# Reordering one batch's attention and two batches' norms ahead of the expert loop of an attention and mixture-of-experts kernel

## The chip, the cores and the metric

The kernel runs on one core of a Trainium2 chip. The metric is the device time of one execution in microseconds (us), the median of several runs. The profile is of one further execution of the same program; its times count from the first instruction on the core.

## The reference

Four batches of 512 tokens with 128 features go through a cross-attention (77 keys for each batch) and then a mixture of 8 experts of which each token takes 2. Cut to what matters:

```python
def attn(query, key, value):
    q, k, v = query @ Wq.T + bq, key @ Wk.T + bk, value @ Wv.T + bv
    return softmax(q @ k.T) @ v

def ffn(x):                                   # x: tokens x 128
    probs = softmax(x @ router_w.T)           # 8 experts
    topk_w, sel = top_k(probs, 2)
    combine = (one_hot(sel, 8) * topk_w[..., None]).sum(axis=1)
    h = einsum('td,eid->tei', x, w1)
    y = h[..., 256:] * silu(h[..., :256])
    return einsum('tei,ehi,te->th', y, w2, combine)

x = x + attn(layernorm(x), ctx, ctx)
x = x + ffn(layernorm(x))
```

## The kernel before, in words

All four batches (B = 4, each of J = 4 blocks of 128 tokens) are attended first; each token's normalised row is then written twice into a table in device memory, x_sorted, at places sorted by expert (the scatters, one indirect DMA for each block and choice). After that a loop takes the sorted rows 128 at a time. A tile of rows has one expert; there are 39 tiles, in 20 pairs. The tiles come in three groups. Group 0 (pairs 0 to 3) holds tiles that are surely full once batches 0 and 1 are placed, group 1 (pairs 4 to 7) those that are full once batch 2 is placed, group 2 (pairs 8 to 19) the rest, and it includes tiles that end in padding.

Each engine runs its own list in the order in which it is written out by hand, and engines wait for one another by semaphores. Nothing is planned by a scheduler.

**GpSimd (POOL), lines 443 to 497.** `second_norm(b)` makes 1/sqrt(var + eps) for a batch with an add and a power, each over a [128, 4] tile. `scatter(b, c)` issues four indirect DMAs (line 468). The order is: norm 0, scatter(0,0), norm 1, scatter(0,1), scatter(1,0), scatter(1,1), norm 2, norm 3, then the scatters of batches 2 and 3, then the sending back of the loop's results (line 476).

**VectorE (DVE), lines 971 to 1045.** `attend(b)` adds the attention to x, `second_stats(b)` makes mean and variance (lines 743 and 746), `select(b)` picks the experts, `place(b)` gives every row its place, `norm_bias(b)` (line 748) makes -mean/std for ScalarE, `split_w1(e)` (line 883) makes the low part of one expert's weights, `full_tiles(g)` and `tile_rows` (lines 816 and 778) work out which rows the tiles of a group hold, `move_tables(g)` (line 810) copies that table where the queues and TensorE can read it, `fill_rows` (line 854) makes the addresses of the padding.

**TensorE (PE), lines 1194 to 1254.** `transpose_attn(b)`, `weigh_values(b)`, `count(b)` are a batch's part; `transpose_tables(g)` (line 1176) turns a table column into a row; `keep_busy(10)` (line 1187) runs ten matmuls that nobody reads. In the loop, TensorE does for q the `expand` of pair q (three matmuls for a tile, lines 1150 to 1153), then `transpose_rows(q + 1)` (line 1138, which waits for the pair's two loads), `transpose_y(q - 1)` and `contract(q - 2)`.

**ScalarE (ACT), lines 599 to 639.** After `move_eT(3)` come `normalise(2)`, `normalise(3)` (line 549, four activations each) and a Silu that loads the loop's function table (line 628); then the loop's work, beginning with `round_x(0)` (line 582).

**The load queue (SP), lines 382 to 394.** For each group it waits for the table and for the scatters of the group's last batches (for group 0 those of batches 0 and 1, for group 1 those of batch 2, for group 2 those of batch 3 and all padding), then issues its loads one by one (line 349), reading each address from a table. After group 0's eight loads it issues four writes of padding (line 339), and one more behind each pair of group 1:

```python
                for q in range(PFIRST[g], PFIRST[g] + NPAIR[g]):
                    load_pair(q)
                    if g == 1:
                        fill_pads(E - NPAIR[1] + q - PFIRST[1], 1)
                if g == 0:
                    fill_pads(0, E - NPAIR[1])
```

Of the kernel before, what the change touches and what calls it, by code (L numbers as in the profile page):

```python
# [5 lines left out]
def xattn_moe_kernel(  # L6
# [22 lines left out]
    ALU = mybir.AluOpType  # L29
# [64 lines left out]
    with ctx, nc.allow_low_precision(reason="sums of whole numbers below 2**24, kept as integers"):  # L94
        def sb(name, shape, dt=fp32):
            return ctx.enter_context(nc.sbuf_tensor(name, shape, dt))
# [30 lines left out]
        ones_b = sb("ones_b", [P, P], bf16)  # L127
        before_f = sb("before_f", [P, P])
        before_b = sb("before_b", [P, P], bf16)
        half_neg = sb("half_neg", [P, J])  # L130
        zeros = sb("zeros", [P, NSPARE * W])
        iota_e = sb("iota_e", [P, E])
        tile_no = sb("tile_no", [P, 1])
# [269 lines left out]
        @block.gpsimd  # L403
        def _(pool):
            nc.gpsimd.memset(ident[:], 0.0).then_inc(s_ident0, 1)
            nc.gpsimd.memset(half_neg[:], -0.5).then_inc(s_half, 1)
            nc.gpsimd.memset(before_f[:], 1.0).then_inc(s_before0, 1)
            pool.wait_ge(s_ident0, 1)
            nc.gpsimd.affine_select(out=ident[:], in_=ident[:], compare_op=ALU.not_equal, fill=1.0, base=0,
                                    pattern=[[-1, P]], channel_multiplier=1).then_inc(s_ident, 1)  # L410
            pool.wait_ge(s_before0, 1)
            nc.gpsimd.affine_select(out=before_f[:], in_=before_f[:], compare_op=ALU.is_gt, fill=0.0, base=0,
                                    pattern=[[1, P]], channel_multiplier=-1).then_inc(s_before1, 1)
            nc.gpsimd.memset(v[:, :, XW:XV], 1.0).then_inc(s_vones, 1)
            nc.gpsimd.memset(under[:], 1.0).then_inc(s_under0, 1)
            nc.gpsimd.memset(ones_b[:], 1.0).then_inc(s_onesb, 1)
            nc.gpsimd.memset(pick[:], 0.0).then_inc(s_pad, 1)
            nc.gpsimd.memset(zeros[:], 0.0).then_inc(s_zeros0, 1)
            nc.gpsimd.memset(jumps[:], 1.0).then_inc(s_weight0, 1)
            pool.wait_ge(s_zeros0, 1)  # L420
            nc.gpsimd.memset(zeros[:].bitcast(i32).rearrange("p (n w) -> p n w", w=W)[:, :, D:W], NOWHERE
                             ).then_inc(s_zeros, 1)
            pool.wait_ge(s_under0, 1)
            nc.gpsimd.affine_select(out=under[:], in_=under[:], compare_op=ALU.is_gt, fill=0.0, base=0,
                                    pattern=[[1, SEG], [-1, SEG]], channel_multiplier=0).then_inc(s_under, 1)
            pool.wait_ge(s_weight0, 1)
            nc.gpsimd.memset(jumps[:, G - 1, 1, :].rearrange("p (h e) -> p h e", e=E)[:, :, E - 1:E], 1.0 - E
                             ).then_inc(s_weight, 1)
            nc.gpsimd.iota(iota_e[:], pattern=[[1, E]], base=0, channel_multiplier=0,
                           allow_small_or_imprecise_dtypes=True)  # L430
            nc.gpsimd.iota(row0[:, 0, :], pattern=[[CAP, E]], base=0, channel_multiplier=0,
                           allow_small_or_imprecise_dtypes=True)
            nc.gpsimd.iota(row0_127[:], pattern=[[CAP, E]], base=1 - P, channel_multiplier=0,
                           allow_small_or_imprecise_dtypes=True)
            nc.gpsimd.iota(tile_no[:], pattern=[[0, 1]], base=0, channel_multiplier=1,
                           allow_small_or_imprecise_dtypes=True)
            nc.gpsimd.iota(tile_row[:], pattern=[[0, 1]], base=0, channel_multiplier=P,
                           allow_small_or_imprecise_dtypes=True).then_inc(s_iota, 1)
            nc.gpsimd.iota(xn2[:].bitcast(i32)[:, :, :, D].rearrange("p (b j) c -> p b j c", j=J),
                           pattern=[[2 * J * P, B], [2, J], [1, 2]], base=0, channel_multiplier=2 * J  # L440
                           ).then_inc(s_homes, 1)

            def first_norm(b):
                r = slice(b * J, (b + 1) * J)
                pool.wait_ge(s_mv, J * (b + 1))
                nc.gpsimd.tensor_scalar(veps[:, r], mv[:, r, 1], EPS, None, ALU.add).then_inc(s_veps, 1)
                pool.wait_ge(s_half, 1)
                pool.wait_ge(s_veps, b + 1)
                nc.gpsimd.tensor_tensor(rstd[:, r], veps[:, r], half_neg[:], ALU.pow).then_inc(s_rstd, 1)

            def second_norm(b):
                r = slice(b * J, (b + 1) * J)
                pool.wait_ge(s_mv2, J * (b + 1))
                nc.gpsimd.tensor_scalar(veps2[:, r], mv2[:, r, 1], EPS, None, ALU.add).then_inc(s_veps2, 1)
                pool.wait_ge(s_veps2, b + 1)
                nc.gpsimd.tensor_tensor(rstd2[:, r], veps2[:, r], half_neg[:], ALU.pow).then_inc(s_rstd2, 1)

            def scatter(b, c):

                pool.wait_ge(s_homes, 1)  # L460
                pool.wait_ge(s_slots, b + 1)
                for j in range(J):
                    if b == 0:
                        pool.wait_ge(s_xn_v, j + 1)
                    else:
                        pool.wait_ge(s_xn_a, (b - 1) * J + j + 1)
                    i = c * J + j
                    nc.gpsimd.indirect_dma_start(  # L468
                        out=x_sorted, out_offset=bass.IndirectOffsetOnAxis(ap=slots[:, b, i:i + 1], axis=0),
                        in_=xn2[:, b * J + j, c, :], in_offset=None,  # L470
                        bounds_check=ROWS - 1).then_inc(s_scat[b], 16)

            def send_back(q):
                pool.wait_ge(s_ob, q + 1)
                for i in range(len(tiles_of(q))):
                    nc.gpsimd.indirect_dma_start(  # L476
                        out=y_tok, out_offset=bass.IndirectOffsetOnAxis(ap=xt[:, q % NX, i, D:W].bitcast(u32), axis=0),
                        in_=ob[:, q % NOB, i, :], in_offset=None,
                        bounds_check=2 * N * P - 1, oob_is_err=False).then_inc(s_back[q % NOB], 16)

            first_norm(0)
            first_norm(1)
            first_norm(2)
            first_norm(3)
            second_norm(0)
            scatter(0, 0)
            second_norm(1)
            scatter(0, 1)
            scatter(1, 0)
            scatter(1, 1)  # L490
            second_norm(2)
            second_norm(3)
            for b in range(2, B):
                scatter(b, 0)
                scatter(b, 1)
            for q in range(PAIRS):
                send_back(q)
# [152 lines left out]
        def _(dve):  # L650
# [94 lines left out]
                    dve.wait_ge(s_st2, n + 1)  # L745
                    nc.vector.bn_aggr(mv2[:, n, :], st2[:, n, :]).then_inc(s_mv2, 1)

            def norm_bias(b):
                r = slice(b * J, (b + 1) * J)
                dve.wait_ge(s_rstd2, b + 1)  # L750
                nc.vector.scalar_tensor_tensor(out=nbias2[:, r], in0=mv2[:, r, 0], scalar=-1.0, in1=rstd2[:, r],  # L751
                                               op0=ALU.mult, op1=ALU.mult).then_inc(s_nb2, 1)

            def normalise(b):
                dve.wait_ge(s_rstd2, b + 1)
# [54 lines left out]
            def move_tables(g):  # L810
                n = NT[g]
                dve.wait_ge(s_tab_ps, g + 1)
                nc.vector.tensor_copy(tab[:, g, :, 0:n], tab_of(g).rearrange("p (c n) -> p c n", c=2)
                                      ).then_inc(s_tab, 1)
# [64 lines left out]
            def split_w1(e):  # L879
                dve.wait_ge(s_w1[e // W_PACK], 16)  # L880
                dve.wait_ge(s_w1hi, e + 1)
                at = e * 4 * F
                nc.vector.tensor_tensor(w1[:, at + 2 * F:at + 4 * F], w1_raw[:, e, :],  # L883
                                        w1[:, at:at + 2 * F].bitcast(fp32), ALU.subtract).then_inc(s_w1lo, 1)
# [110 lines left out]
            split_w1(0)  # L995
            split_w1(1)
            place(1)
            norm_bias(1)
            attend(2)
            second_stats(2)  # L1000
            select(2)
# [2 lines left out]
            place(2)  # L1004
            full_tiles(0)
            split_w1(2)
            move_tables(0)
            split_w1(3)
            attend(3)
            second_stats(3)  # L1010
            select(3)
            split_w1(4)
            split_w1(5)
            place(3)
            fill_rows()
            norm_bias(2)
            full_tiles(1)
            split_w1(6)
            split_w1(7)
            norm_bias(3)  # L1020

            split_x(0)
            move_tables(1)
# [25 lines left out]
        def _(pe):  # L1049
# [166 lines left out]
            count(1)  # L1216
            weigh_values(2)
            count(2)
            transpose_tables(0)
            transpose_attn(3)  # L1220
            weigh_values(3)
            count(3)
            keep_busy(10)
# [71 lines left out]
```

## Time and profile before

| | us |
|---|---|
| median of 3 runs | 142.17 |
| lowest and highest run | 140.96, 142.18 |
| the profiled execution, its own time | 141.41 |
| its span, first to last instruction | 139.7 |

Of the span, TensorE is busy for 93.4 us, VectorE for 87.5, GpSimd for 84.8 and ScalarE for 60.7. The mean granted clock of TensorE is 0.837 of full speed. In rows of the timeline, the first number is the start, the second the length, both in us; "x8" is the number of merged instructions, and the bracket is the engine's idle time before them with what ended it. PE is a matmul, PEld a weight load, SPq an issue of the load queue. PEclk is 1.00 at 2.4 GHz and 0.50 at 1.2 GHz.

### The profile page before, as it was taken

The numbers are of one execution on the slowest core, as the hardware profiler recorded it, in microseconds if no ns is written. First come the engines' busy times: TensorE is split into PE (matmuls) and PEld (weight loads), VectorE is DVE, ScalarE is ACT, GpSimd is POOL, SyncE is SP. The second block draws the span as 40 slices with busy tenths as digits, with TensorE's granted clock in tenths as the row PEclk, the third lists the DMA queues.
The fourth block names the chain that finished last, engine by engine and source line by source line (L and its number), as shares of the span: only waits on it lengthen the run. The fifth ranks groups of instructions, "written<-read, shape, count | busy, mean of one in ns | idle before, by whom it ended". The sixth has DMA issues, their size and how long they took to land. (4 is left out here: it accounts for less than half of the span.)

```text
span 139.7 us, 2773 instructions
## 1 busy us (share of the span) xinstructions
PE 93.4 (67%) x552; PEld 75.1 (54%) x552; DVE 87.5 (63%) x365; ACT 60.7 (43%) x147; POOL 84.8 (61%) x111
## 2 busy tenths in 40 slices
PE   1599960961171841867999979999989999950000
PEld 1599950851060310645878858888768778840000
DVE  6566999989838990277465435475945455428722
ACT  4223781642310239245555535555455555512430
POOL 8336433887777867777877663665555556777200
PEclk9999997555555586599999999999999999998555
DMA  2899990101111134332453233433332110078352
GB/s 62 232 297 352 409 386 31 61 19 59 59 54 40 36 68 126 113 97 78 120 122 100 79 100 78 113 97 95 99 92 57 60 41 17 25 260 278 117 216 75
DMA packets 14569, 16.83 MB, mean 121 GB/s; under 512 B 2423, under 2 KB 11208, under 8 KB 14424
## 3 DMA queue, kind: packets, MB, share of 16 engines
q1 hardware_dynamic: 11992, 11.90, 28.1%
q0 software_dynamic: 2272, 4.22, 9.3%
q10 hardware_dynamic: 288, 0.52, 1.0%
q8 instruction: 6, 0.10, 0.3%
q14 instruction: 11, 0.09, 0.2%
HBM read 10.38 MB, written 6.71 MB: 122 GB/s over the span
## 5 line engine op out<-in xcount | busy, mean ns | idle before, releaser
L476 POOL DMA_INDIRECT y_tok<-ob,xt x39 | 38.0, 975 | 22.2 <-DVE ob L968 14.2
L468 POOL DMA_INDIRECT x_sorted<-xn,slots x32 | 31.8, 993 | 12.3 <-issue 8.4
L960 DVE TENSOR_TENSOR y<-bank,sg 128x256 f32<-128x256 f32 x39 | 16.4, 424 | 17.9 <-ACT sg L589 17.2
L589 ACT ACTIVATE sg<-bank 128x256 f32<-128x256 f32 x39 | 15.0, 384 | 27.6 <-PE bank L1153 27.6
L1171 PE MATMUL bank<-w,yT 128*128 x156 | 20.9, 277 | 1.3 <-DVE ob L968 0.7
L1150 PE MATMUL bank<-w,xhT 128*128 x39 | 17.8, 455 | 4.3 <-ACT xhT L582 3.9
L1171 PEld LDWEIGHTS bank<-w,yT 128*128 128x128 f32 x156 | 19.0, 192 | 1.8 <-issue 1.8
L1153 PE MATMUL bank<-w,xlT 128*128 x39 | 15.9, 407 | 0.0
L1151 PE MATMUL bank<-w,xhT 128*128 x39 | 15.9, 407 | 0.0
L968 DVE COPY ob<-bank 128x256 f32<-128x256 f32 (+1 forms) x20 | 8.4, 418 | 10.7 <-PE bank L1171 10.7
L596 ACT ACTIVATE yT<-bank 128x512 f32<-128x512 f32 (+1 forms) x20 | 11.7, 586 | 1.4 <-PE bank L1162 0.5
L953 DVE TENSOR_TENSOR xlT<-bank,xhT 128x256 fp32r<-128x256 f32 (+1 forms) x20 | 8.3, 416 | 6.3 <-ACT xhT L582 5.9
L549 ACT ACTIVATE xn<-x,nbias,rstd 128x256 f32<-128x256 f32 x12 | 6.2, 590 | 13.4 <-DVE nbias L751 13.4
L1162 PE MATMUL bank<-ident,y 128*128 128x128 f32 x78 | 11.8, 273 | 0.0
L1138 PE MATMUL bank<-ident,xt 128*128 128x128 f32 x39 | 8.3, 293 | 5.2 <-DVE w L883 2.1
L1150 PEld LDWEIGHTS bank<-w,xhT 128*128 128x128 f32 x39 | 7.6, 195 | 6.2 <-issue 5.3
L1138 PEld LDWEIGHTS bank<-ident,xt 128*128 128x128 f32 x39 | 4.3, 145 | 12.2 <-issue 11.9
L1162 PEld LDWEIGHTS bank<-ident,y 128*128 128x128 f32 x78 | 9.1, 142 | 0.2
L582 ACT ACTIVATE xhT<-bank 128x256 fp32r<-128x256 f32 (+1 forms) x20 | 7.5, 377 | 3.5 <-PE bank L1138 2.9
L1153 PEld LDWEIGHTS bank<-w,xlT 128*128 128x128 f32 x39 | 7.6, 196 | 2.0 <-DVE xlT L953 0.2
L1151 PEld LDWEIGHTS bank<-w,xhT 128*128 128x128 f32 x39 | 7.7, 197 | 0.8
L1116 PE MATMUL bank<-v,eT 77*128 77x137 f32 x32 | 6.9, 378 | 1.7 <-issue 1.7
(154 smaller groups left out, 152.8 us busy)
## 6 DMA issues: line engine op xcount, KB each, us to landing
xt<-x_sorted SPq DMA_DIRECT2D x39, 64.5 KB, 1.9
w_raw<-w_cols SPq DMA_DIRECT2D x4, 512.0 KB, 8.4
w_raw<-y_tok SPq DMA_DIRECT2D x3, 512.0 KB, 5.4
x<-x_rows SPq DMA_DIRECT2D x4, 256.0 KB, 6.4
xT<-x_cols SPq DMA_DIRECT2D x4, 256.0 KB, 6.7
w<-w_cols SPq DMA_DIRECT2D x1, 1024.0 KB, 11.5
out<-res SPq DMA_DIRECT2D x3, 256.0 KB, 3.2
y_tok<-ob,xt POOLq DMA_INDIRECT x39, 2.3
```

The costliest lines, as they stand in the source:

```text
L468: nc.gpsimd.indirect_dma_start(out=x_sorted, out_offset=bass.IndirectOffsetOnAxis(ap=slots[:, b, i:i + 1], axis=0), in_=xn2[:, b * J + j, ...
L476: nc.gpsimd.indirect_dma_start(out=y_tok, out_offset=bass.IndirectOffsetOnAxis(ap=xt[:, q % NX, i, D:W].bitcast(u32), axis=0), in_=ob[:, q ...
L589: nc.scalar.activation(sg[:, k % NSG, :], h_ps[k % 2][:, 0:F], ACT.Silu).then_inc(s_sg, 1)
L596: nc.scalar.activation(yT[:, q % 2, 0:n, :], yT_ps[:, 0:n * F].rearrange("p (n f) -> p n f", n=n), ACT.Copy).then_inc(s_yT, 1)
L960: nc.vector.tensor_tensor(y[:, k % NY, :], h_ps[k % 2][:, F:2 * F], sg[:, k % NSG, :], ALU.mult).then_inc(s_y, 1)
L968: nc.vector.tensor_copy(ob[:, q % NOB, 0:n, :], o_ps[:, 0:n * D].rearrange("p (n d) -> p n d", n=n)).then_inc(s_ob, 1)
L1138: last = nc.tensor.transpose(xT_ps[:, i * P:(i + 1) * P], xt[:, q % NX, i, 0:D], ident[:])
L1150: nc.tensor.matmul(o, high, w_high, start=True, stop=False)
L1151: nc.tensor.matmul(o, high, w_low, start=False, stop=False)
L1153: nc.tensor.matmul(o, low, w_high, start=False, stop=True).then_inc(s_h, 1)
L1162: last = nc.tensor.transpose(yT_ps[:, at:at + P], y[:, k % NY, c * P:(c + 1) * P], ident[:])
L1171: last = nc.tensor.matmul(o_ps[:, i * D:(i + 1) * D], yT[:, q % 2, i, c * P:(c + 1) * P], w2[:, bass.ds(experts[k] * (2 * D) + c * D, D)], ...
```

## The change

It does five things. On TensorE, `transpose_attn(3)` goes ahead of `transpose_tables(0)`. On VectorE, `split_w1(3)` goes ahead of `move_tables(0)`, so `attend(3)` follows `move_tables(0)` at once. On GpSimd, the norms of batches 2 and 3 become one (an add and a power over [128, 8]), and stand between the second and the third scatter of `scatter(1, 1)` in place of behind the fourth. On VectorE, one `norm_bias(2, 4)` stands ahead of `place(3)` in place of two, and `split_w1(6)` and `split_w1(7)` go ahead of `full_tiles(1)`. The constant tile of the power's exponent is twice as wide.

```diff
-        half_neg = sb("half_neg", [P, J])
+        half_neg = sb("half_neg", [P, 2 * J])
...
-            def second_norm(b):
-                r = slice(b * J, (b + 1) * J)
-                pool.wait_ge(s_mv2, J * (b + 1))
-                nc.gpsimd.tensor_scalar(veps2[:, r], mv2[:, r, 1], EPS, None, ALU.add).then_inc(s_veps2, 1)
-                pool.wait_ge(s_veps2, b + 1)
-                nc.gpsimd.tensor_tensor(rstd2[:, r], veps2[:, r], half_neg[:], ALU.pow).then_inc(s_rstd2, 1)
-
-            def scatter(b, c):
+            def second_norm(b, z):
+
+                r = slice(b * J, z * J)
+                pool.wait_ge(s_mv2, J * z)
+                nc.gpsimd.tensor_scalar(veps2[:, r], mv2[:, r, 1], EPS, None, ALU.add).then_inc(s_veps2, z - b)
+                pool.wait_ge(s_veps2, z)
+                nc.gpsimd.tensor_tensor(rstd2[:, r], veps2[:, r], half_neg[:, 0:(z - b) * J], ALU.pow
+                                        ).then_inc(s_rstd2, z - b)
+
+            def scatter(b, c, blocks=range(J)):
...
-                for j in range(J):
+                for j in blocks:
...
-            scatter(1, 1)
-            second_norm(2)
-            second_norm(3)
+            scatter(1, 1, range(0, J // 2))
+            second_norm(2, 4)
+            scatter(1, 1, range(J // 2, J))
...
-            def norm_bias(b):
-                r = slice(b * J, (b + 1) * J)
-                dve.wait_ge(s_rstd2, b + 1)
+            def norm_bias(b, z):
+
+                r = slice(b * J, z * J)
+                dve.wait_ge(s_rstd2, z)
...
             full_tiles(0)
             split_w1(2)
+            split_w1(3)
             move_tables(0)
-            split_w1(3)
             attend(3)
             second_stats(3)
             select(3)
             split_w1(4)
             split_w1(5)
+            norm_bias(2, 4)
             place(3)
             fill_rows()
-            norm_bias(2)
-            full_tiles(1)
             split_w1(6)
             split_w1(7)
-            norm_bias(3)
+            full_tiles(1)
...
+            transpose_attn(3)
             transpose_tables(0)
-            transpose_attn(3)
             weigh_values(3)
```

## Rows read from the trace of the kernel before

**Rows 1.** Windows: five engines' busy us (instructions), PEclk, DMA share, GB/s.

```profile
20.00:22.00 2.00, 0.73 (x13) 0.46 (x12) 1.78 (x9) 0.53 (x2) 0.64 (x1) 1.00 0.45 183
22.00:24.00 2.00, 0.00 (x0) 0.00 (x0) 1.97 (x8) 0.20 (x1) 1.15 (x1) 0.61 0.01 5
...
53.00:54.00 1.00, 0.11 (x1) 0.00 (x0) 0.00 (x0) 1.00 (x4) 0.70 (x2) 0.59 0.55 130
...
60.00:122.00 62.00, 58.13 (x370) 47.48 (x370) 35.71 (x100) 32.49 (x76) 39.48 (x41) 1.00 0.31 82
```

**Rows 2.** Timeline of TensorE's matmuls, 48 to 86 us.

```profile
56.45 0.79 PE L1150 MATMUL bank<-w,xhT 128*128 x1 [3.35 <-ACT xhT L582]
...
59.18 0.63 PE L1138 MATMUL bank<-ident,xt 128*128 128x128 f32 x2
...
60.93 0.39 PE L1153 MATMUL bank<-w,xlT 128*128 x1
...
61.63 0.40 PE L1153 MATMUL bank<-w,xlT 128*128 x1
...
78.77 0.41 PE L1138 MATMUL bank<-ident,xt 128*128 128x128 f32 x2
...
82.82 0.41 PE L1138 MATMUL bank<-ident,xt 128*128 128x128 f32 x2 [0.90 <-DMA xt<-x_sorted]
```

**Rows 3.** Timeline of the load queue, 40 to 104 us.

```profile
47.48 8.08 SPq L349 DMA_DIRECT2D xt<-x_sorted  x8
56.35 4.16 SPq L339 DMA_DIRECT2D x_sorted<-zeros  x4
63.21 1.48 SPq L349 DMA_DIRECT2D xt<-x_sorted  x2
...
73.55 1.44 SPq L349 DMA_DIRECT2D xt<-x_sorted  x2
...
78.67 24.86 SPq L349 DMA_DIRECT2D xt<-x_sorted  x22
```

**Rows 4.** Waits of the load queue: us in total, times, longest.

```profile
SPq L388 <- DMA x_sorted<-xn,slots: 37.1, 2, 35.2
...
SPq L388 <- DMA x_sorted<-zeros: 1.6, 1, 1.6
```

**Rows 5.** Timeline of GpSimd, 0 to 72 us.

```profile
44.06 0.97 POOL L468 DMA_INDIRECT x_sorted<-xn,slots  x1 [0.30 <-issue]
45.05 0.25 POOL L454 TENSOR_SCALAR veps<-mv 128x4 f32<-128x4 f32 x1
45.38 1.04 POOL L456 TENSOR_TENSOR rstd<-veps,half_neg 128x4 f32<-128x4 f32 x1
46.42 0.77 POOL L454 TENSOR_SCALAR veps<-mv 128x4 f32<-128x4 f32 x1
...
49.40 1.11 POOL L468 DMA_INDIRECT x_sorted<-xn,slots  x1 [1.04 <-ACT xn L549]
...
58.60 0.97 POOL L468 DMA_INDIRECT x_sorted<-xn,slots  x1 [0.30 <-issue]
```

**Rows 6.** Timeline of all engines, 20 to 50 us: batch 3's attention.

```profile
38.05 0.17 PE L1184 MATMUL bank<-ident,row_col 8*1 8x8 f32 x1 [3.87 <-DVE row_col L807]
...
39.35 0.59 ACT L538 ACTIVATE eT<-bank 77x512 f32<-77x512 f32 x1 [3.19 <-PE bank L1105]
...
40.12 1.87 PEld L1116 LDWEIGHTS bank<-v,eT 77*128 77x128 f32 x8 [1.19 <-issue]
...
42.35 0.18 DVE L714 RECIPROCAL rsum<-bank 128x3 f32<-128x3 f32 x1 [2.67 <-PE bank L1116]
...
44.48 0.36 DVE L746 BATCH_NORM_AGGREGATE mv<-st 128x2 f32<-128x6 f32 x4
```

**Rows 7.** Timeline of all engines, 49.5 to 75 us: ScalarE ahead of the loop.

```profile
52.45 2.07 ACT L549 ACTIVATE xn<-x,nbias,rstd 128x256 f32<-128x256 f32 x4 [2.48 <-DVE nbias L751]
...
54.54 1.28 ACT L628 ACT_TABLE_LOAD   x1
```

More of the change, by code:

```diff
@@ L448, in first_norm @@
                 pool.wait_ge(s_veps, b + 1)
-                nc.gpsimd.tensor_tensor(rstd[:, r], veps[:, r], half_neg[:], ALU.pow).then_inc(s_rstd, 1)
-            def second_norm(b):
-                r = slice(b * J, (b + 1) * J)
-                pool.wait_ge(s_mv2, J * (b + 1))
-                nc.gpsimd.tensor_scalar(veps2[:, r], mv2[:, r, 1], EPS, None, ALU.add).then_inc(s_veps2, 1)
-                pool.wait_ge(s_veps2, b + 1)
-                nc.gpsimd.tensor_tensor(rstd2[:, r], veps2[:, r], half_neg[:], ALU.pow).then_inc(s_rstd2, 1)
-            def scatter(b, c):
+                nc.gpsimd.tensor_tensor(rstd[:, r], veps[:, r], half_neg[:, 0:J], ALU.pow).then_inc(s_rstd, 1)
+            def second_norm(b, z):
[6 more added lines that the diff above has]
+            def scatter(b, c, blocks=range(J)):
                 pool.wait_ge(s_homes, 1)
                 pool.wait_ge(s_slots, b + 1)
-                for j in range(J):
+                for j in blocks:
                     if b == 0:
@@ L484, in _ @@
             first_norm(3)
-            second_norm(0)
+            second_norm(0, 1)
             scatter(0, 0)
-            second_norm(1)
+            second_norm(1, 2)
             scatter(0, 1)
             scatter(1, 0)
-            scatter(1, 1)
-            second_norm(2)
-            second_norm(3)
+            scatter(1, 1, range(0, J // 2))
+            second_norm(2, 4)
+            scatter(1, 1, range(J // 2, J))
             for b in range(2, B):
@@ L746, in second_stats @@
                     nc.vector.bn_aggr(mv2[:, n, :], st2[:, n, :]).then_inc(s_mv2, 1)
-            def norm_bias(b):
-                r = slice(b * J, (b + 1) * J)
-                dve.wait_ge(s_rstd2, b + 1)
+            def norm_bias(b, z):
+                r = slice(b * J, z * J)
+                dve.wait_ge(s_rstd2, z)
                 nc.vector.scalar_tensor_tensor(out=nbias2[:, r], in0=mv2[:, r, 0], scalar=-1.0, in1=rstd2[:, r],
-                                               op0=ALU.mult, op1=ALU.mult).then_inc(s_nb2, 1)
+                                               op0=ALU.mult, op1=ALU.mult).then_inc(s_nb2, z - b)
             def normalise(b):
@@ L997, in _ @@
             place(1)
-            norm_bias(1)
+            norm_bias(1, 2)
             attend(2)
```

## The prediction

> **What bounds the kernel now.** I read the windows first. From 60 to 122 us TensorE is busy for 58.13 of 62 us at the full clock [rows 1]: the loop goes at TensorE's pace, about 3.2 us a pair (59.18 to 78.77 for six pairs is 3.27; the next step is 3.15 without its wait) [rows 2]. Whatever delays or advances pair 8 and later pairs goes to the end almost unchanged. The page's chain of waits names only the last store, so I looked for the wait that ends last ahead of pair 8. TensorE's timeline has it: the transposes of pair 8 wait 0.90 us for the load of their rows [rows 2]. That load is the first of group 2, at 78.67 on the load queue [rows 3]. So up to here the load queue sets the time, and TensorE has 0.9 us to spare.
>
> What sets the load queue? Its waits give two for scatters, 37.1 us in total, the longest 35.2, so the other is 1.9; and one of 1.6 us for the padding [rows 4]. The long one stands ahead of group 0: the last scatter of batch 1 starts at 44.06 [rows 5] and the first load at 47.48 [rows 3], 3.42 us later. Then eight loads and four writes of padding follow without a break, one in 1.1 to 1.3 us, the last issue starting at 60.15 (56.35 + 4.16 - 0.36) [rows 3]. Then comes the 1.9 us wait for batch 2's scatters, whose last starts at 58.60 [rows 5], and group 1 starts at 63.21. Behind it every issue is one after another (the 1.6 us wait for the last padding among them) until pair 8. The queue thus has two entries, batch 1's last scatter and batch 2's last scatter. The second decides now, and the first could come 1.9 us later before it decided.
>
> **The change part by part.** *Attention of batch 3, earlier.* ScalarE's last exponential of batch 3 ended at 36.16 (39.35 less its idle 3.19) [rows 6]. TensorE stood until 38.05 for VectorE's table, made the table's transposes and only then those of the attention. In the new order the attention's transposes go ahead: at most 1.13 us (38.22 to 39.35) behind 36.16, and the copy's 0.59 us, so by 37.9 at the latest, inside TensorE's wait for the table. The table goes at 38.05 as before, `weigh_values(3)` follows at 38.2 in place of 40.12, and `attend(3)` starts at 40.45 in place of 42.35. VectorE is ready: it was idle for 2.67 us ahead of 42.35, so from 39.68, and the two instructions that are swapped add no work [rows 6]. `move_tables(0)` gets 0.7 us later at most (its split goes first), which hides under the load queue's wait until 47 us. Variances of batch 3: 44.84 (44.48 + 0.36) becomes 42.95.
>
> *One norm inside scatter(1, 1).* POOL's second scatter of this call ends at 42.49 (45.03 less two of 0.97 + 0.30) [rows 5], so POOL stands idle some 0.5 us for the variances. The add starts at about 43.0 and the power at 43.3 (45.38 - 45.05 = 0.33 later). The trace has no power of 8 columns. Its 4 columns take 1.04 us, and the add over the same tile 0.25 [rows 5]. If all of it were a fixed cost, 8 columns took 1.04; if none were, 2.08; an add delayed beside a weight split took 0.77, some 0.5 more [rows 5], so the worst is 2.6. I put the 0.8 us between power and add on the four columns, 0.2 each: 0.25 + 8 x 0.2 = 1.85, ending at 45.15. Of this the Trainium skill speaks in "GPSIMD Engine Reference", section "Performance versus the Vector engine": an instruction there is a software loop over the elements of a partition. By that rule the time grows with the columns, while the bare row leaves 1.04 open; the rule gives the delay below, the other 0.8 us less of it.
>
> Two scatters still have to go: 45.15 + 0.30 + 1.11 + 0.30 puts the start of batch 1's last at 46.86, against 44.06: **2.8 us later** (2.0 with a power of 1.04, 3.6 with 2.6). Removed are two adds and two powers behind the fourth scatter and the 1.04 us wait at 49.40 for ScalarE [rows 5]. Batch 2's scatters then start at 48.1 and go at 1.27 us; the last starts at 57.0 against 58.60, **1.6 us earlier**.
>
> *The load queue.* Group 0 starts at 47.48 + 2.8 = 50.3. The run of twelve issues behind it moves along, so the queue is ready for group 1 at 61.3 + 2.8 = 64.1. Batch 2's rows, at 63.21 - 1.6 = 61.6, are no longer what it waits for. Group 1, the padding behind its pairs, and pair 8 come 64.1 - 63.2 = **0.9 us later**. This is where the gain of 1.6 us on POOL goes.
>
> *Loop start.* `norm_bias(2, 4)` is at 45.3, so ScalarE normalises in 2 x 2.07 us and loads its table in 1.28 [rows 7], done by about 51.3, ahead of pair 0's rows. VectorE's splits 6 and 7, needed by the first expand, now go ahead of `full_tiles(1)`. The first expand then waits for the loads at 50.3 only: with pair 8's 4.15 us from issue to transposes as the upper bound, and 1 to 1.5 us to the expand, it starts at 54.5 to 56 in place of 56.45 [rows 2]. None of these 0.5 to 2 us reaches the end, because pair 8 comes later, not earlier.
>
> *The wait at pair 8.* TensorE would arrive at 81.92 - (0.5 to 2), 79.9 to 81.4, and the rows at 83.7: 2.3 to 3.8 us of waiting, against 0.90. Part may fall on pairs 4 to 7, but from pair 7's load to pair 8's the queue takes 5.12 us (73.55 to 78.67) [rows 3], and TensorE 3.15 for a pair, so about 2.0 stay at pair 8. Does the granted clock survive this? The wait of 0.90 left it at 1.00 (60 to 122). In the window from 20 TensorE worked 0.73 of 2 us, nothing in the next, and the mean of 0.61 there says that it fell near 22.4, at most 1.7 us after the last matmul; it fell again near 53.2 [rows 1]. A wait of 2 to 3.8 us is beyond the one, so I expect a fall to 1.2 GHz. Its price: the six expands of pair 0, at the low level, took 2.73 us (0.455 each), the later ones 0.233 (60.93 to 61.63 for three) [rows 2]: 6 x 0.22 = **1.3 us** for a pair. It is 0 if the clock holds and some 2.6 if two pairs are caught. [...]
>
> **Sum.** From the profiled execution's own 141.41 us: + 0.9 (load queue) + 1.3 (clock) = 143.6. That execution lies 0.76 below the median of 142.17 and inside the three runs' spread, which I take as the uncertainty of the base.
>
> **The rivals.**
> - *The clock holds through the wait:* 141.41 + 0.9 = 142.3. For it: TensorE would still make pairs 4 to 7, and the wait may be spread over them. Against: the 2.0 us that stay.
> - *The power's time does not grow:* group 0 only 2.0 late, group 1 0.1 late: 141.5, or 142.8 with a fall.
> - *Batch 2's scatters stay the gate (faster):* if batch 1's last scatter is no more than 0.3 us later (1.9 of slack less 1.6), group 1 starts at 61.6 and everything behind goes 1.6 earlier: 139.8. The loop starts early enough. It needs the power hidden in POOL's 0.5 us of idling, or a queue that issues faster than 1.1 us; the rows show neither.
> - *The attention comes no earlier,* some wait keeping it where it was: POOL then holds batch 1's last scatter until variances at 44.84, starting it at about 48.8, 4.8 late, group 1 2.9 late: 144.3, with the fall 145.6. Against: the idle stretches of rows 6.
>
> **How the numbers follow.** Chances: forecast 0.50, clock holds 0.22, power does not grow 0.10, batch 2 the gate 0.12, attention no earlier 0.06. The range 141.0 to 144.8 leaves out the fast rival and part of the last one. One per cent, 1.4 us, is about what a measurement of this kernel can tell from no change. Slower by over 1%: the forecast's 0.50 less 0.05 where part of the low clock falls into the wait, and the last rival's, about 0.50 together. Within 1%: 0.22, 0.10 and that 0.05, rounded to 0.38. Faster by over 1%: 0.12.
>
> **What would show it.** Right: `weigh_values(3)` near 38.2; a power of about 1.85 us over 8 columns; batch 1's last scatter near 46.9; the first load near 50.3; no scatter wait ahead of group 1, which starts near 64; a wait at pair 8 of over 2 us, and a PEclk of 0.50 behind it. Wrong: a wait for scatters still ahead of group 1, pair 8's load before 78.7, or a clock of 1.00 all through the loop.

## The result and the profile after

Over 20 runs each on the same chip the changed kernel took 142.16 us in the median, the kernel before 141.58. The ratio is 1.0072 with a 95% interval of [1.0048, 1.0096]. The medians thus differ by 0.6 us, and the ratio stands for 1.0 us (0.0072 x 141.58): here and below a median is over all runs, while a ratio leaves out the runs in a second, slower state of the core, so that the two differ by some tenths of a microsecond or more. The predicted 143.6 was 1.4 too high, the range held the time, and the rival of 142.3 came closest. The profiled execution took 141.9 us, its span is 140.2.

The waits of the load queue in the changed kernel (us in total, times, longest):

```profile
SPq L388 <- DMA x_sorted<-xn,slots: 37.8, 1, 37.8
...
SPq L388 <- DMA x_sorted<-zeros: 1.4, 1, 1.4
```

One wait for scatters is left where [rows 4] had two. The queue no longer stands for batch 2 ahead of group 1. Its timeline:

```profile
50.49 8.19 SPq L349 DMA_DIRECT2D xt<-x_sorted  x8
59.51 4.15 SPq L339 DMA_DIRECT2D x_sorted<-zeros  x4
64.62 1.60 SPq L349 DMA_DIRECT2D xt<-x_sorted  x2
...
79.68 23.80 SPq L349 DMA_DIRECT2D xt<-x_sorted  x21
```

Against [rows 3] the first load is 3.01 us later, group 1 1.41 later and pair 8's load 1.01 later. GpSimd's timeline says why (line numbers are 1 to 3 higher than before):

```profile
42.91 0.25 POOL L455 TENSOR_SCALAR veps<-mv 128x8 f32<-128x8 f32 x1
43.30 1.67 POOL L457 TENSOR_TENSOR rstd<-veps,half_neg 128x8 f32<-128x8 f32 x1
45.17 1.11 POOL L470 DMA_INDIRECT x_sorted<-xn,slots  x1 [0.20 <-issue]
46.58 1.46 POOL L470 DMA_INDIRECT x_sorted<-xn,slots  x1 [0.30 <-ACT xn L551]
...
57.29 0.97 POOL L470 DMA_INDIRECT x_sorted<-xn,slots  x1 [0.30 <-issue]
```

Batch 1's last scatter went from 44.06 [rows 5] to 46.58 and became half a microsecond longer. Batch 2's last went from 58.60 to 57.29, and nothing waits for it now. The chain that ended last (each piece of work traced back to what released it) named before no more than VectorE's last addition, not the last store, as the prediction has it. Now it runs through this place (start, length, what):

```profile
46.58 2.80 DMA x_sorted<-xn,slots
49.47 0.52 SPq L348
...
77.03 1.87 DMA x_sorted<-zeros
80.78 1.90 DMA xt<-x_sorted
82.81 0.41 PE bank L1140 x2
```

Read it from below: pair 8's transposes start when their rows land; the load goes out behind the last padding; and from there back every issue follows another, to the landing of batch 1's last scatter. TensorE's own timeline:

```profile
38.05 2.17 PE L1118 MATMUL bank<-v,eT 77*128 77x137 f32 x8
...
54.93 0.79 PE L1152 MATMUL bank<-w,xhT 128*128 x1 [0.56 <-ACT xhT L584]
...
57.66 0.63 PE L1140 MATMUL bank<-ident,xt 128*128 128x128 f32 x2
...
58.85 0.79 PE L1152 MATMUL bank<-w,xhT 128*128 x1 [0.56 <-ACT xhT L584]
...
62.76 0.50 PE L1152 MATMUL bank<-w,xhT 128*128 x1
...
82.81 0.41 PE L1140 MATMUL bank<-ident,xt 128*128 128x128 f32 x2 [1.52 <-DMA xt<-x_sorted]
...
124.79 0.77 PE L1173 MATMUL bank<-w,yT 128*128 x4 [0.71 <-DVE ob L971]
```

Batch 3's values are weighed at 38.05, in place of 40.12 [rows 6]. The loop starts 1.5 us earlier (54.93 against 56.45 [rows 2]), but its first two pairs run at the low clock (expands of 0.79 and 0.79, then 0.50), and TensorE reaches pair 8 at 81.29 (82.81 less 1.52), only 0.63 earlier than before. There it waits 1.52 us. Windows of the changed kernel (columns as in [rows 1]):

```profile
53.00:62.50 9.50, 7.66 (x21) 5.53 (x22) 3.52 (x15) 2.58 (x7) 7.06 (x9) 0.50 0.45 108
...
81.00:83.00 2.00, 0.48 (x4) 0.22 (x3) 0.85 (x2) 0.39 (x2) 1.58 (x2) 1.00 0.38 110
83.00:86.00 3.00, 3.00 (x21) 2.44 (x20) 1.14 (x3) 1.38 (x4) 0.58 (x2) 1.00 0.32 83
```

The granted clock is 1.00 in the wait and behind it. The fall for which 1.3 us were put in did not come.

One thing has to be kept apart. In these two profiled executions pair 8's transposes start at the same moment, 82.82 and 82.81, though the load is issued 1.01 us later after the change: the rows took 4.15 us from issue to use before and 3.13 after. TensorE's last matmuls start together too, at 124.79 and, in the kernel before, at 124.77:

```profile
124.77 0.71 PE L1171 MATMUL bank<-w,yT 128*128 x4 [0.71 <-DVE ob L968]
```

So the two traces show the queue's delay, but not how it reaches the end; the 0.5 us between their spans arises behind the loop. That the change costs something is read from the runs alone.

### The profile page after: what moved, and what is told of

Read it like the earlier page. It is cut to its first block, busy times and chain, and to the rows that moved or that the text cites. A ratio compares the mean times of both kernels' runs of the same rounds, so it can differ in the third digit from the quotient of the medians.

```text
span 140.2 us, 2775 instructions
## 1 busy us (share of the span) xinstructions
PE 95.5 (68%) x552; PEld 76.3 (54%) x552; DVE 87.3 (62%) x364; ACT 60.9 (43%) x147; POOL 85.6 (61%) x109
## 4 chain that ended last, share of the span: by engine, by line
PE 33%; issue 18%; SPq 17%; POOL 14%; DMA 11%; DVE 3%; ACT 1%; POOLq 1%; DVEq 0%; ACTq 0%
POOL x_sorted L470 8%; PE bank L1173 7%; SPq L348 6%; SPq L349 5%; POOL y_tok L478 4%; PE bank L1152 4%; PE bank L1164 3%; PE bank L1155 3%; PE bank L1153 3%; PE bank L1140 3%; PE bank L1098 3%; DMA xT<-x_cols 3%; SPq L338 3%; SPq L339 2%; DMA w_raw<-y_tok 2%
## 5 line engine op out<-in xcount | busy, mean ns | idle before, releaser
L478 POOL DMA_INDIRECT y_tok<-ob,xt x39 | 39.1, 1002 | 23.6 <-DVE ob L971 15.7
L470 POOL DMA_INDIRECT x_sorted<-xn,slots x32 | 32.7, 1023 | 11.4 <-issue 7.7
L1152 PE MATMUL bank<-w,xhT 128*128 x39 | 18.2, 467 | 1.2 <-ACT xhT L584 1.1
L1153 PE MATMUL bank<-w,xhT 128*128 x39 | 16.3, 419 | 0.0
L1140 PE MATMUL bank<-ident,xt 128*128 128x128 f32 x39 | 8.8, 307 | 7.4 <-DMA xt<-x_sorted 5.5
L1152 PEld LDWEIGHTS bank<-w,xhT 128*128 128x128 f32 x39 | 7.9, 201 | 3.2 <-issue 2.2
L1153 PEld LDWEIGHTS bank<-w,xhT 128*128 128x128 f32 x39 | 8.0, 204 | 0.9
L1107 PE MATMUL bank<-ident,attn 128*77 128x128 f32 x16 | 4.2, 401 | 5.3 <-ACT attn L535 5.3
```

The source lines that it names most:

```text
L470: nc.gpsimd.indirect_dma_start(out=x_sorted, out_offset=bass.IndirectOffsetOnAxis(ap=slots[:, b, i:i + 1], axis=0), in_=xn2[:, b * J + j, ...
L478: nc.gpsimd.indirect_dma_start(out=y_tok, out_offset=bass.IndirectOffsetOnAxis(ap=xt[:, q % NX, i, D:W].bitcast(u32), axis=0), in_=ob[:, q ...
L1140: last = nc.tensor.transpose(xT_ps[:, i * P:(i + 1) * P], xt[:, q % NX, i, 0:D], ident[:])
L1152: nc.tensor.matmul(o, high, w_high, start=True, stop=False)
L1153: nc.tensor.matmul(o, high, w_low, start=False, stop=False)
```

## The experiments

The theory after the result: pair 8, and with it the end, is set by the load queue's unbroken run behind batch 1's last scatter, and the change moved that scatter. The rivals: the low clock at the start of the loop costs the microsecond; batch 2's scatters or the new order of VectorE do. Each kernel was timed against the kernel before on the same chip. Where no line of a kernel's profile stands, the reading rests on its times alone.

### The attention alone, and all but the attention

`attention_only` is the kernel before with nothing but the two swaps of batch 3's attention:

```diff
             split_w1(2)
-            move_tables(0)
             split_w1(3)
+            move_tables(0)
             attend(3)
...
-            transpose_tables(0)
             transpose_attn(3)
+            transpose_tables(0)
```

> The kernel before with batch 3's attention early, the norms as before. Queue theory: batch 1's last scatter stays at 44.06; the norm of batch 2 is as before, but place(3) and norm_bias(2) come earlier, so batch 2's scatters wait less for ScalarE and go some 0.5 to 0.8 us earlier; pair 8's load follows by as much: 140.7 to 141.0, against 141.4. If the early attention were itself the loss, this would be slower than the kernel before.

Measured: 140.92 against 141.57, ratio 0.9942 [0.9902, 0.9983]. These two swaps make the kernel before a little faster by themselves. Its load queue and TensorE at pair 8, in an execution that took 1.6 us more than this median:

```profile
77.62 25.84 SPq L349 DMA_DIRECT2D xt<-x_sorted  x23
```

```profile
82.35 0.41 PE L1138 MATMUL bank<-ident,xt 128*128 128x128 f32 x2 [0.76 <-DMA xt<-x_sorted]
```

From the issue of this load to the transposes it was 4.73 us, against 4.15 before and 3.13 in the changed kernel; the last section comes back to this.

`attention_late` is the other half: the changed kernel with the same two swaps undone.

> The changed kernel with batch 3's attention back where it was (its transposes behind the table's, move_tables(0) ahead of split_w1(3)); the joint norm stays between batch 1's scatters. Queue theory: the variances come 1.9 us later, GpSimd holds batch 1's last two scatters for them, the first load moves from 50.5 to about 52.4 and pair 8's from 79.7 to about 81.6: 1.9 us over the changed kernel, about 144.0. Rival (TensorE's start of the loop at the low clock is what costs): a later start alone, with TensorE still early at pair 8, costs nothing beyond 0.5, 142.5.

Measured: 144.36 against 141.57, ratio 1.0167 [1.0095, 1.024]. Two lines of GpSimd's timeline in it:

```profile
44.79 0.24 POOL L455 TENSOR_SCALAR veps<-mv 128x8 f32<-128x8 f32 x1 [2.53 <-DVE mv L748]
...
48.46 1.46 POOL L470 DMA_INDIRECT x_sorted<-xn,slots  x1 [0.30 <-ACT xn L551]
```

Pair 8's load and what follows, in the load queue's timeline:

```profile
82.17 21.36 SPq L349 DMA_DIRECT2D xt<-x_sorted  x19
```

Pair 8's transposes, in TensorE's:

```profile
85.50 0.41 PE L1140 MATMUL bank<-ident,xt 128*128 128x128 f32 x2 [1.61 <-DMA xt<-x_sorted]
```

GpSimd stands 2.53 us for batch 3's variances with two of batch 1's scatters behind it. The last scatter is 1.88 later than in the changed kernel, pair 8's load 2.49, its transposes start 2.69 later, the span is 2.5 longer (142.7), and the median, of four runs, is 2.2 higher (1.3 by the ratios). Here the time follows the queue, all the way to the end. This is also the rival "the attention comes no earlier" of the prediction, put at 144.3 and measured at 144.36.

### The norm behind batch 1's scatters

`norm_behind` keeps all of the change but the place of the joint norm:

```diff
-            scatter(1, 1, range(0, J // 2))
+            scatter(1, 1)
             second_norm(2, 4)
-            scatter(1, 1, range(J // 2, J))
```

> The changed kernel with all four scatters of scatter(1, 1) ahead of the joint norm. Queue theory (pair 8 is set by the load queue, whose two entries are batch 1's and batch 2's last scatter): batch 1's last scatter is back at about 44.3, the first load at 47.6, the queue is ready for group 1 at 61.4, and batch 2's rows, 1.5 us earlier than in the kernel before (last scatter about 57.1), are what it waits for; group 1 near 61.7, pair 8's load near 77.2, the time 1.5 us under the kernel before: about 140.1. Rival (the loss lies in TensorE's start of the loop at the low clock): ScalarE is ready 2 us later than in the changed kernel, the first expand at 53.9 in place of 54.93, the time about 141.2. Rival (the joint norm itself is what costs): its place does not matter, 142.2.

Measured: 140.67 against 141.43, ratio 0.993 [0.9891, 0.9969]. Moving these two instructions turns 0.7% slower into 0.7% faster, some 2 us (1.5 by the medians); the queue theory's 140.1 was 0.6 too low. So neither the order of VectorE nor the wider power itself costs the time, only its standing ahead of two scatters that the queue waits for. And against `attention_only` (0.9942) nothing more is gained that shows: the attention is the part that pays. The path is less clear. The load queue and TensorE at pair 8, in an execution that took 0.7 us more than the median:

```profile
78.26 25.27 SPq L349 DMA_DIRECT2D xt<-x_sorted  x22
```

```profile
82.39 0.41 PE L1139 MATMUL bank<-ident,xt 128*128 128x128 f32 x2 [0.96 <-DMA xt<-x_sorted]
```

The load goes out 1.42 us earlier than in the changed kernel, but the rows take 4.13 us, and the transposes start only 0.42 earlier. How the whole gain gets to the end isn't shown.

### The queue between group 1 and pair 8

If the queue sets pair 8, a shorter queue must help. The four writes of padding that go one behind each pair of group 1 are moved two and two behind pairs 4 and 5, so that the last of them has landed when group 2 comes up:

```diff
                     load_pair(q)
-                    if g == 1:
-                        fill_pads(E - NPAIR[1] + q - PFIRST[1], 1)
+                    if g == 1 and q - PFIRST[1] < 2:
+                        fill_pads(E - NPAIR[1] + 2 * (q - PFIRST[1]), 2)
```

`pads_two_and_two` does this to the changed kernel, `before_pads` to the kernel before.

> The changed kernel, with the four writes of padding of group 1 put two behind pair 4 and two behind pair 5, none behind pairs 6 and 7. Queue theory: the wait of 1.4 us for the last padding goes, pair 8's load comes 1.1 us earlier (78.6), pairs 5 and 6 come 1 to 2 us later and TensorE waits there instead; time 141.1, 1.1 below the changed kernel. Rival (TensorE's own pace sets the time): pairs 5 and 6 late cost 1 us, 143.

> The kernel before with the padding two and two, nothing else. Queue theory: pair 8's load comes 1.5 us earlier (77.2), but TensorE only waited 0.90 us for it, so 0.7 to 0.9 us are gained: 140.8. If the time did not change, the queue would not have been what bounds the kernel before.

Measured: 141.84 against 141.43, ratio 1.0021 [0.9985, 1.0056], and 141.02 against 141.43, 0.9964 [0.9924, 1.0004]. Both move the right way, by 0.7 and 0.5 us by the ratios, less than expected, and neither interval excludes that nothing happened (the first overlaps that of the change). In the first the wait did not go, it moved ahead. TensorE's timeline of `pads_two_and_two` at pairs 5 and 6:

```profile
72.54 0.41 PE L1140 MATMUL bank<-ident,xt 128*128 128x128 f32 x2 [0.97 <-DMA xt<-x_sorted]
...
76.99 0.41 PE L1140 MATMUL bank<-ident,xt 128*128 128x128 f32 x2 [1.30 <-DMA xt<-x_sorted]
```

So the padding alone doesn't free TensorE when the queue has started late. In `before_pads` the wait at pair 8 is gone, and yet its transposes start only 0.26 us earlier than before:

```profile
82.56 0.41 PE L1138 MATMUL bank<-ident,xt 128*128 128x128 f32 x2
```

In that execution TensorE itself came no sooner: its granted clock from 60 to 65 us was 0.50, where the kernel before had 1.00. So the trace doesn't tell what the shorter queue is worth to the kernel before.

With the norm put back as well, the padding should free TensorE: `norm_behind_pads` is both edits on the changed kernel, `attention_only_pads` the two swaps and the padding on the kernel before.

> Both edits on the changed kernel: four scatters ahead of the joint norm, and the padding two and two. Queue theory: group 1 near 61.7, pair 8's load near 75.7, its rows in place about when TensorE gets there (79.5 to 80.5), against 82.82 in the kernel before: 2.3 to 3 us less, 138.6 to 139.3. Rival (TensorE's start sets the time): no more than the 1 us of norm_behind, 141.2.

> attention_only (the kernel before with batch 3's attention early) and the padding two and two. Queue theory: the gains add, 0.6 us from batch 2's earlier scatters and 0.5 us from the padding, down to TensorE's own pace: about 140.1, as norm_behind_pads, so that the joint norm is worth nothing beside them. If the joint norm itself brings something, this stays above norm_behind_pads, near 140.8.

Measured: 140.09 against 141.43, ratio 0.9896 [0.9841, 0.995], and 140.2 against 141.34, 0.9921 [0.9886, 0.9955]. Both beat both kernels, and they can't be told apart by their times: the joint norm, the early normalising and the order of the splits are worth nothing that shows. The load queue's timeline in `norm_behind_pads`:

```profile
47.56 8.19 SPq L349 DMA_DIRECT2D xt<-x_sorted  x8
...
61.94 1.58 SPq L349 DMA_DIRECT2D xt<-x_sorted  x2
...
70.99 30.63 SPq L349 DMA_DIRECT2D xt<-x_sorted  x27
```

and pair 8's transposes in TensorE's:

```profile
80.82 0.41 PE L1139 MATMUL bank<-ident,xt 128*128 128x128 f32 x2
```

The queue starts where it did before (47.48), doesn't stop for batch 2, and goes through from 70.99; pair 8 starts without a wait, 2.0 us ahead of the changed kernel. By the times, `attention_only_pads` gets as far with the early attention and the shorter queue alone.

One more step was tried on it: `norm_behind_pads_bias` moves `norm_bias(2, 4)` behind `split_w1(7)`.

> norm_behind_pads with norm_bias(2, 4) behind split_w1(7), so that VectorE does not stand 2.5 us idle ahead of place(3) and the splits. There TensorE did not wait for pair 8 any more, so its start counts now: the first expand, at 55.2, comes 1 to 1.5 us earlier, as ScalarE is ready at 53.2. The load queue allows pair 8 at 78.5 in place of 80.8. Queue theory with TensorE bound behind it: 0.8 to 1.5 us below norm_behind_pads, 138.7 to 139.4. Rival (the queue still sets pair 8): no change, 140.1.

Measured: 140.91 against 141.57, ratio 0.9965 [0.9929, 1.0002]. A miss: it was not faster than 140.09. Why was not followed up.

### The longer scatter

The last scatter of batch 1 took 1.46 us and not 0.97. `split_w1(6)` and `split_w1(7)`, which the change moved ahead of `full_tiles(1)`, run at that time (45.91 to 47.20). `splits_behind` puts them back:

```diff
             fill_rows()
+            full_tiles(1)
             split_w1(6)
             split_w1(7)
-            full_tiles(1)
```

> The changed kernel with split_w1(6) and split_w1(7) behind full_tiles(1) again. In the changed kernel batch 1's last scatter took 1.46 us while these two splits ran, and 0.97 elsewhere. If the splits stretch it, it takes 0.97 to 1.1 here, and the first load comes some 0.5 us earlier after that scatter's start (3.4 us in place of 3.9), near 50.0; the time moves by less than the interval can tell (141.7). If the stretch has another cause, it stays at 1.46.

GpSimd's timeline of it:

```profile
46.55 0.97 POOL L470 DMA_INDIRECT x_sorted<-xn,slots  x1 [0.30 <-ACT xn L551]
```

The load queue's:

```profile
49.95 8.21 SPq L349 DMA_DIRECT2D xt<-x_sorted  x8
...
79.60 23.73 SPq L349 DMA_DIRECT2D xt<-x_sorted  x21
```

TensorE's, at pair 8:

```profile
82.72 0.41 PE L1140 MATMUL bank<-ident,xt 128*128 128x128 f32 x2 [1.92 <-DMA xt<-x_sorted]
...
84.21 0.48 PE L1152 MATMUL bank<-w,xhT 128*128 x1
```

The scatter is back at 0.97 and the first load 0.54 us earlier than in the changed kernel: the stretch is the splits'. But of the 0.54 only 0.08 is left at pair 8's load in this execution; the issues in between took the rest. The time, 141.91 against 141.52, ratio 1.0039 [0.9985, 1.0092], can't be told from the change's. Note also the wait of 1.92 us at pair 8, with expands of 0.48 behind it: the full clock.

### What the clock does in a wait

Two kernels ask whether a fall of the clock at pair 8 would have cost what was predicted. `clock_kept` is the changed kernel with 30 matmuls that nobody reads ahead of the loop in place of 10, so that TensorE comes to the loop at the full clock. `wait_at_pair_8` has these too, and all four paddings behind pair 7, to gather the queue's delay at pair 8.

```diff
-            keep_busy(10)
+            keep_busy(30)
...
-                    if g == 1:
-                        fill_pads(E - NPAIR[1] + q - PFIRST[1], 1)
+                    if g == 1 and q == PFIRST[2] - 1:
+                        fill_pads(E - NPAIR[1], NPAIR[1])
```

> The changed kernel with 30 in place of 10 of TensorE's unread matmuls, so that they end near 53 and the loop starts at the full clock. It takes out the two pairs at 1.2 GHz (2.6 us of TensorE's time). Queue theory: pair 8's load does not move, TensorE waits about 4 us for pairs 4 to 8 in place of 1.8, and nothing is gained: 142.2 if the clock holds through that wait, 143.5 if it falls. Rival (the slow start is the loss): 139.6.

> clock_kept with all four writes of padding of group 1 behind pair 7, so that TensorE's waiting for pairs 4 to 7 goes and what the queue makes it wait is gathered in front of pair 8: about 3 us at one place, where the changed kernel has 1.5. Pair 8's load comes 0 to 0.4 us later than in clock_kept. If a wait of that length lets the clock fall, the windows behind it show PEclk 0.50 and the time is 1.3 us over clock_kept, near 144.2; if the clock holds, 142.9 to 143.3.

Measured: 142.94 against 141.57, ratio 1.0058 [1.0013, 1.0104], and 144.52 against 141.34, 1.0122 [1.0037, 1.0207]. The rival that the low clock at the loop's start costs the microsecond falls: with the full clock from the first pair on (expands of 0.49 where the changed kernel has 0.79) the time is the changed kernel's within the intervals. (In the profiled execution of `clock_kept` the queue too was later, pair 8's load at 81.65, so it isn't a clean price of the clock.) In the second kernel the wait did not gather at pair 8, where it was 1.68; the larger one came at pair 4. That gave a comparison that was not planned: a wait of the same length at the same pair in both. TensorE's timeline at pair 4 in `clock_kept`:

```profile
69.84 0.41 PE L1140 MATMUL bank<-ident,xt 128*128 128x128 f32 x2 [1.89 <-DMA xt<-x_sorted]
...
73.05 0.41 PE L1140 MATMUL bank<-ident,xt 128*128 128x128 f32 x2
```

its windows there (columns as in [rows 1]):

```profile
69.00:70.00 1.00, 0.15 (x2) 0.19 (x3) 0.00 (x0) 0.00 (x0) 0.70 (x1) 1.00 0.49 136
70.00:71.00 1.00, 1.00 (x11) 1.00 (x11) 0.29 (x1) 0.66 (x2) 0.69 (x2) 1.00 0.28 84
```

the same pair in `wait_at_pair_8`:

```profile
68.41 0.41 PE L1140 MATMUL bank<-ident,xt 128*128 128x128 f32 x2 [1.90 <-DMA xt<-x_sorted]
...
72.98 0.38 PE L1140 MATMUL bank<-ident,xt 128*128 128x128 f32 x2
```

and its windows:

```profile
69.00:70.00 1.00, 1.00 (x8) 1.00 (x7) 0.42 (x1) 0.84 (x2) 0.88 (x1) 0.56 0.52 129
70.00:71.00 1.00, 1.00 (x6) 1.00 (x6) 0.00 (x0) 0.00 (x0) 0.70 (x2) 0.50 0.55 129
```

Where the clock fell, the pair took 4.57 us (68.41 to 72.98), where it held 3.21: a price of 1.36 us for one fall. But the waits are 1.90 and 1.89. Nor did the clock fall in the wait: from 68.5 to 69.0, when TensorE was already at work again, the granted clock is 1.00, and from 69.0 to 69.5 it is 0.62.

## Why the prediction was right and wrong

*Right: the attention.* Weighing starts at 38.05 (38.2 predicted), the add of the joint norm at 42.91 (43.0), the power at 43.30 (43.3).

*Right in kind, a little off in size: the power.* 1.67 us where 1.85 was taken between bounds of 1.04 and 2.08. It grows with the columns, by some 0.16 us each ((1.67 - 1.04) / 4). The last scatter started at 46.58 (46.86).

*A term left out: the splits beside the scatter.* Their move was followed only to the first expand. On GpSimd it made the last scatter 0.49 us longer, which `splits_behind` takes away again. The prediction had priced such a stretch for the add ahead of the power, but not for a scatter. The short power and the long scatter about cancel: first load at 50.49 (50.3).

*Right: the queue's two entries.* Batch 2's scatters stopped deciding (one wait in place of two), their gain, 1.3 us (1.6 predicted), reached nothing, and pair 8's load was late by 1.01 (0.9 predicted). `norm_behind` and `attention_late` move batch 1's last scatter one way and the other, and the time goes with it: that the norm's place costs the time is shown.

*Not shown: that the 0.9 goes to the end as it is.* The runs' 0.6 to 1.0 us agrees with it. But in the traces of the two kernels pair 8's transposes and TensorE's last matmul start at the same moments. The delay is followed to the end only in `attention_late`, where it is larger.

*Wrong: the wait at pair 8 and its price, the term of + 1.3.* The sum's base and its + 0.9 give 142.3, and 142.16 was measured; the clock's term is what failed. The time still lay in the range because the range was wide enough for a sum without this term, not because the term was right; and the sign of being wrong that the prediction named, a clock of 1.00 all through the loop, held from 64 to 122 us. Two things were off in the term. The wait was 1.52 us, not 2.0 to 3.8: the rows needed 3.13 us from issue to use where the 4.15 of one row of before had been taken to put them at 83.7, and TensorE arrived at the late end of the range (81.29), because two pairs of the early start ran at 1.2 GHz. And the step "a wait of 2 to 3.8 us is beyond the one, so I expect a fall" rested on two points, a wait of 0.90 that left the clock and a stop ahead of the loop that didn't. The runs put waits between them: 1.52 in the changed kernel, 1.61, 1.68, 1.89 and 1.92 held the clock, one of 1.90 lost it. At this length the fall is an exception here. No wait in the loop was as long as the 2.0 to 3.8 us predicted, so what the clock does there stays open. The price itself, 1.3, was right: 1.36 where it came.

## What to carry to other kernels

When an instruction is moved ahead of work that a queue waits for, price it by that queue's slack and not by the idle time of its own engine: here 2 us on GpSimd cost nothing that shows behind the last scatter, and 1.5 to 2 us ahead of it (`norm_behind` against the changed kernel). Where one queue issues a long run without a break, look for every entry into it; relieving the entry that decides now gains only down to the next one. And a delay at an issue isn't yet a delay at the use: here a load issued 1.01 us later had its rows ready at the same moment, so follow a delay to the instruction that waits before adding it to the time.

## What the runs showed of the hardware that was not expected

*An operation of GpSimd that started while a weight split ran on VectorE was longer by most of what was left of the split; one that started ahead of the split was not.* VectorE in the changed kernel, and two powers, one of 4 columns in the kernel before and one of 8 in `norm_behind_pads_bias`:

```profile
43.72 1.29 DVE L886 TENSOR_TENSOR w<-w_raw,w 128x512 fp32r<-128x512 f32 x2
...
45.91 1.29 DVE L886 TENSOR_TENSOR w<-w_raw,w 128x512 fp32r<-128x512 f32 x2
```

```profile
28.34 1.34 POOL L456 TENSOR_TENSOR rstd<-veps,half_neg 128x4 f32<-128x4 f32 x1
```

```profile
49.18 2.14 POOL L457 TENSOR_TENSOR rstd<-veps,half_neg 128x8 f32<-128x8 f32 x1
```

The scatter at 46.58 started 0.62 us ahead of the end of the splits (47.20) and took 0.49 longer than at 46.55 in `splits_behind`, where the splits start at 49.33. The power of 4 columns started 0.44 ahead of the end of two splits (27.50 to 28.78) and took 1.34 in place of 1.04; the one of 8 columns started 0.61 ahead of the end of a split (49.10 to 49.79) and took 2.14 in place of 1.67. But the changed kernel's power started at 43.30, ahead of the splits of 43.72 to 45.01, and took 1.67, as long as in `norm_behind`, where VectorE stood still beside it. A scatter at 38.74, beside the split that the change moved ahead of `move_tables(0)` (38.10 to 39.39), took 1.50; this filled the half microsecond for which the prediction saw GpSimd idle ahead of the add. The Trainium skill, "SBUF — State Buffer", section "🔬 SBUF: two separate sides", says that VectorE and GpSimd share a pair of ports as an exclusive lock, which a VectorE operation with two inputs in SBUF contends for with a GpSimd operation that reads there, the later one standing still. GpSimd's side agrees with that. By the same rule the splits of 43.72 should have stood still for the power that had started ahead of them, and the trace doesn't show it: the two took 1.29 us there and at 45.91 alike.

*The length of a wait alone doesn't say whether TensorE's clock survives.* The two waits of 1.89 and 1.90 us at pair 4 show this. What told them apart stays open.

*From the issue of pair 8's load to the transposes that wait for it* took 3.13, 3.33, 3.12, 3.19 and 3.11 us in the changed kernel, `attention_late`, `splits_behind`, `clock_kept` and `wait_at_pair_8`, where the load was issued at 79.60 or later, and 4.15, 4.13 and 4.73 in the kernel before, `norm_behind` and `attention_only`, where it was issued at 78.67 or earlier. In five of these eight, with issues from 77.62 to 79.68, the transposes start within half a microsecond (82.35 to 82.82). What holds the early ones back is open, and two of the three come from executions longer than their kernel's median.
